# Two-layer graph network: the second layer's edges gathered in 17 tiles per 32 node groups in place of 9 per 16

## The edit

Four units (32 groups) now share 17 tiles, so there are 25 windows in place of 49, and 416 gathers in place of 440. Three tiles of a window are shared by neighbouring units; the last one, `(30, 2)`, ends at the window's border. A tile belongs to the unit in which it starts: 5, 4, 4 and 4 tiles for the four units of a window. A unit covers 13, 16, 16 and 16 tile-groups (14 and 14 before); each is one matmul and 128 columns of selection. The edge rows go to one ring of five units in place of a ring of four and a separate ring for shared tiles, and the selection matrices have a ring of four in place of five. The tables are still made in five rounds, with four tiles for 25 windows in a round in place of two for 49; their chain of borders has 17 links in place of nine. 18 one-element transfers fill the borders behind the last group.

```diff
 UG = 8
-UG2 = 2 * UG
-SPANS = ((0, 2), (1, 3), (3, 3), (4, 4), (6, 4), (8, 4), (10, 3), (12, 3), (14, 2))
+PW = 4
+UGW = PW * UG
+SPANS = ((0, 2), (1, 3), (3, 3), (5, 3), (6, 4), (8, 4), (10, 4), (12, 4), (14, 4), (16, 4), (18, 4), (20, 4), (22, 4),
+         (24, 4), (26, 4), (28, 4), (30, 2))
 PT = len(SPANS)
 UT = 5
 LB2 = 2
 XE2 = 8
 XS2 = 14
 FIRST = (4, 2)
-ROUNDS = -(-PT // 2)
-UPPER = 64
+R2 = 32
+ROUNDS = -(-PT // 4)
...
-    NP2 = NU2 // 2
+    NW = -(-NU2 // PW)
     NG2 = NU2 * UG
-    assert NU2 % 2 == 0 and XE2 % 2 == 0 and NP2 <= P and NG2 - 2 == GROUPS and NG2 - 2 == UN * NU - 1
-    assert SPANS[UT - 1][0] < UG < SPANS[UT - 1][0] + SPANS[UT - 1][1] and SPANS[UT - 2][0] + SPANS[UT - 2][1] <= UG <= SPANS[UT][0]
-    assert SPANS[PT - 1][0] >= UG2 - 2 and PT == 2 * UT - 1
+    LAST = GROUPS - (NW - 1) * UGW
...
-        idx2 = sb("idx2", [P, PT * NP2], u32)
-        plc2 = sb("plc2", [P, PT * NP2], f32)
-        small2 = sb("small2", [P, 67], f32)
+        idx2 = sb("idx2", [P, PT * NW], u32)
+        plc2 = sb("plc2", [P, PT * NW], f32)
+        small2 = sb("small2", [P, 99], f32)
...
-        rows2 = UPPER + NP2
-        ends2, from2, wrong2 = small2[0:rows2, 15:32], small2[0:rows2, 32:42], small2[0:rows2, 42:52]
-        minus2, width2, at2 = small2[0:rows2, 52:57], small2[0:rows2, 57:62], small2[0:rows2, 62:67].bitcast(i32)
+        rows2 = 3 * R2 + NW
+        quarters = [slice(R2 * h, R2 * h + R2 if h < 3 else rows2) for h in range(4)]
+        ends2, from2, wrong2 = small2[0:rows2, 15:48], small2[0:rows2, 48:66], small2[0:rows2, 66:84]
+        minus2, width2, at2 = small2[0:rows2, 84:89], small2[0:rows2, 89:94], small2[0:rows2, 94:99].bitcast(i32)
...
+            def inside(u, k):
+                return SPANS[k][0] < (LAST if u // PW == NW - 1 else UGW)
+
+            def owned2(u):
+                return [k for k in range(PT) if SPANS[k][0] // UG == u % PW and inside(u, k)]
+
             def tiles2(u):
-                return UT - u % 2 - (u == NU2 - 1)
+                return len(owned2(u))
 
             def spans2(u):
 
-                first = u % 2 * UG
+                first = u % PW * UG
                 found = []
-                for k in range(u % 2 * (UT - 1), u % 2 * (UT - 1) + UT - (u == NU2 - 1)):
-                    lo, hi = max(SPANS[k][0], first), min(SPANS[k][0] + SPANS[k][1], first + UG)
-                    found.append((k, lo - first, hi - lo, lo - SPANS[k][0]))
+                for k, (start, n) in enumerate(SPANS):
+                    lo, hi = max(start, first), min(start + n, first + UG)
+                    if lo < hi and inside(u, k):
+                        found.append((k, lo - first, hi - lo, lo - start))
                 return found
 
             def landed2(u):
                 first_layer = 16 * UE * len(range(u % XE2, NU, XE))
-                return first_layer + 16 * ((UT - u % 2) * (u // XE2) + tiles2(u))
+                return first_layer + 16 * (tiles2(u % PW) * (u // XE2) + tiles2(u))
...
-                    by = borders_d.rearrange("(r j) o -> r (j o)", j=UG2)
-                    for at in (0, UPPER):
-                        last = at + NP2 - 1
-                        sp.dma_start(ends2[at:last, 0:UG2], by[0:NP2 - 1, :]).then_inc(k_moved2, 16)
-                        sp.dma_start(ends2[at:last, UG2:UG2 + 1], by[1:NP2, 0:1], allow_slow_non_contiguous=True).then_inc(k_moved2, 16)
-                        sp.dma_start(ends2[last:last + 1, 0:UG2 - 1], by[NP2 - 1:NP2, 0:UG2 - 1]).then_inc(k_moved2, 16)
-                        for c in (UG2 - 1, UG2):
-                            sp.dma_start(ends2[last:last + 1, c:c + 1], by[NP2 - 1:NP2, UG2 - 2:UG2 - 1]).then_inc(k_moved2, 16)
+                    by = borders_d.rearrange("(r j) o -> r (j o)", j=UGW)
+                    for at in range(0, 4 * R2, R2):
+                        sp.dma_start(ends2[at:at + NW, 0:UGW], by[0:NW, :]).then_inc(k_moved2, 16)
+                        sp.dma_start(ends2[at:at + NW, UGW:UGW + 1], by[1:NW + 1, 0:1], allow_slow_non_contiguous=True).then_inc(k_moved2, 16)
...
+                        for n in range(UN * NU, NW * UGW + 1):
+                            sp.dma_start(borders_d[n:n + 1, :], borders[TU - 1:TU, TC - 1, UN - 1:UN]).then_inc(k_moved2, 16)
...
-                    for k in range(tiles2(u)):
-                        j = NP2 * (u % 2 * UT + k) + u // 2
-                        nc.gpsimd.indirect_dma_start(out=xe2_of(u)[:, k, :], out_offset=None, in_=x1_d,
+                    for e, k in enumerate(owned2(u)):
+                        j = NW * k + u // PW
+                        nc.gpsimd.indirect_dma_start(out=xe2_of(u)[:, e, :], out_offset=None, in_=x1_d,
...
-            WIDE = max(sum(n for k, g, n, c in spans2(u)) for u in (0, 1)) * P
-            EDGES = 4 * (UT - 1) * D
-            edge2 = spare[:, 0:EDGES].rearrange("p (u e d) -> p u e d", u=4, d=D)
-            sel2 = spare[:, EDGES:EDGES + 3 * WIDE].rearrange("p (u s) -> p u s", u=3)
-            shared2 = an[:, 0, 0:3, :]
-
-            SEL2 = 5
-            spare_sel = [sel2[:, k, :] for k in range(3)] + [sel[:, :, :, :].rearrange("p u e s -> p (u e s)"),
+            WIDE = max(sum(n for k, g, n, c in spans2(u)) for u in range(PW)) * P
+            EDGES = (PW + 1) * UT * D
+            edge2 = spare[:, 0:EDGES].rearrange("p (u e d) -> p u e d", u=PW + 1, d=D)
+            sel2 = spare[:, EDGES:EDGES + 2 * WIDE].rearrange("p (u s) -> p u s", u=2)
+
+            SEL2 = 4
+            spare_sel = [sel2[:, k, :] for k in range(2)] + [sel[:, :, :, :].rearrange("p u e s -> p (u e s)"),
                                                             selT[:, :, :, :, :].rearrange("p u e h s -> p (u e h s)")]
...
-                        for rows_, t in ((slice(0, UPPER), 2 * k), (slice(UPPER, rows2), min(2 * k + 1, PT - 1))):
-                            v.tensor_scalar(minus2[rows_, k:k + 1], col[rows_, 0:1], -float(UG2 * P),
-                                            float(UG2 * P * rows_.start - SPANS[t][0] * P), ALU.mult, ALU.add)
+                        for h, rows_ in enumerate(quarters):
+                            t = min(4 * k + h, PT - 1)
+                            v.tensor_scalar(minus2[rows_, k:k + 1], col[rows_, 0:1], -float(UGW * P),
+                                            float(UGW * P * rows_.start - SPANS[t][0] * P), ALU.mult, ALU.add)
                             v.memset(width2[rows_, k:k + 1], float(SPANS[t][1] * P))
...
-                        v.tensor_copy(at2[0:UPPER, :], from2[0:UPPER, 0:PT:2])
-                        v.tensor_copy(at2[UPPER:rows2, 0:ROUNDS - 1], from2[UPPER:rows2, 1:PT:2]).then_inc(k_borders, 1)
+                        for h, rows_ in enumerate(quarters):
+                            last = v.tensor_copy(at2[rows_, 0:len(range(h, PT, 4))], from2[rows_, h:PT:4])
+                        last.then_inc(k_borders, 1)
...
-                    n = min(2, PT - 2 * k)
-                    filled = slice(2 * NP2 * k, 2 * NP2 * k + NP2 * n)
+                    n = min(4, PT - 4 * k)
+                    filled = slice(4 * NW * k, 4 * NW * k + NW * n)
...
-                        to = edge2[:, u % 4, e, :] if e < UT - 1 else shared2[:, u // 2 % 3, :]
-                        last = a(to, xe2_of(u)[:, e, :], ACT.Relu, bias=nbias[:, j % 2, c:c + 1], scale=rstd[:, j % 2, c:c + 1])
+                        last = a(edge2[:, u % (PW + 1), e, :], xe2_of(u)[:, e, :], ACT.Relu, bias=nbias[:, j % 2, c:c + 1], scale=rstd[:, j % 2, c:c + 1])
...
-                        rows_ = shared2[:, u // 2 % 3, :] if k == UT - 1 else edge2[:, u % 4, k % UT, :]
+                        owner = u - u % PW + SPANS[k][0] // UG
+                        rows_ = edge2[:, owner % (PW + 1), owned2(owner).index(k), :]
```

More of the change, by code:

```diff
@@ L510, in gnn_two_layers @@
     NU2 = -(-GROUPS // UG)
-    NP2 = NU2 // 2
+    NW = -(-NU2 // PW)
     NG2 = NU2 * UG
-    assert NU2 % 2 == 0 and XE2 % 2 == 0 and NP2 <= P and NG2 - 2 == GROUPS and NG2 - 2 == UN * NU - 1
-    assert SPANS[UT - 1][0] < UG < SPANS[UT - 1][0] + SPANS[UT - 1][1] and SPANS[UT - 2][0] + SPANS[UT - 2][1] <= UG <= SPANS[UT][0]
-    assert SPANS[PT - 1][0] >= UG2 - 2 and PT == 2 * UT - 1
+    LAST = GROUPS - (NW - 1) * UGW
+    assert XE2 % PW == 0 and NW <= R2 and NG2 - 2 == GROUPS and NG2 - 2 == UN * NU - 1 and NU2 % PW == 2 and UG < LAST <= 2 * UG
+    assert all(first + n <= UG * (first // UG + 2) for first, n in SPANS) and SPANS[PT - 1][0] + SPANS[PT - 1][1] == UGW
     assert NU - (NQ - 1) * QU == 1 and P < REST < 2 * P
     tab_d = nc.dram_tensor("tab_d", (W, 3), f32, kind="Internal").ap()
-    borders_d = nc.dram_tensor("borders_d", (NG2 + UG2, 1), f32, kind="Internal").ap()
+    borders_d = nc.dram_tensor("borders_d", ((NW + 1) * UGW, 1), f32, kind="Internal").ap()
     scan_d = nc.dram_tensor("scan_d", (NU * UE, 4 * P), f32, kind="Internal").ap()
@@ L1093, in _ @@
                                      ).then_inc(k_moved2, 16)
```

(27 more changed lines are left out.)

## The program it belongs to

```python
def layer_1(x):                      # weighted messages, softmax of the scores over each node's edges
    h = relu(layernorm(x))
    c = concat([h[src], h[dst], relation_embedding[edge_type]]) @ W1 + b1
    b = leaky_relu(c @ w2, 0.01)
    alpha = exp(b - seg_max[dst]) / denom[dst]
    return x + leaky_relu(segment_sum(c * alpha[:, None], dst), 0.01)

def layer_2(x):
    h = relu(layernorm(x))
    agg = segment_sum(h[src], dst)
    deg = segment_sum(1, dst)
    return x + where(deg > 0, agg, h)
```

## Baseline

| | before |
|---|---|
| median of 3 runs | 1626.4 us (1626.22 to 1627.05) |
| profiled execution: time / span | 1628.97 / 1624.2 us |
| TensorE (PE) busy, mean granted clock | 83%, 0.93 |
| VectorE (DVE) busy | 92% |
| ScalarE (ACT) busy | 83% |
| GpSimd (POOL) busy | 70% |
| VectorE busy in 400 to 600 us (first layer) | 197.64 of 200 us |
| TensorE busy in 400 to 600 us (first layer) | 196.75 of 200 us |
| DMA share of 16 engines, 1100 to 1500 us (second layer) | 0.83, 222 GB/s |

### Its profile

How to read it: one execution, slowest core, us unless ns; L and a number is a source line. 1 busy time by engine, 2 the same in 40 slices (tenths; PEclk the granted TensorE clock), 3 DMA queues, 4 the chain that set the end, 5 groups by cost and what they waited for, 6 DMA issues and landing times.

```text
span 1624.2 us, 34191 instructions
## 1 busy us (share of the span) xinstructions
PE 1341.8 (83%) x11755; PEld 1297.7 (80%) x11755; DVE 1488.5 (92%) x4201; ACT 1341.8 (83%) x3524; POOL 1144.2 (70%) x994
## 2 busy tenths in 40 slices
PE   1489999999999999999999996367676676777766
PEld 0479999999999999999999995356666676766766
DVE  6669999999999999999999989599999999999996
ACT  0589999899989898898999992488888888888887
POOL 5678888777866777877787500777777777777772
PEclk9999999999999999999999999598889878787788
DMA  3565766666666666666676556288888888888864
GB/s 99 162 173 146 190 190 188 183 172 183 173 168 185 188 185 168 184 170 181 189 185 189 154 162 164 70 216 219 223 222 225 223 224 215 223 222 224 217 177 126
DMA packets 469364, 298.75 MB, mean 184 GB/s; under 512 B 35662, under 2 KB 438084, under 8 KB 469190
## 3 DMA queue, kind: packets, MB, share of 16 engines
q1 hardware_dynamic: 433942, 243.28, 54.1%
q0 software_dynamic: 35248, 53.28, 13.2%
HBM read 203.78 MB, written 104.34 MB: 190 GB/s over the span
## 4 chain that ended last, share of the span: by engine, by line
PE 32%; DVE 25%; POOL 23%; issue 10%; ACT 3%; DMA 3%; SPq 1%; DVEq 0%; ACTq 0%; POOLq 0%
POOL xe L1125 17%; DVE st L1230 6%; POOL xn L1125 6%; PE c_p L1625 4%; DVE sel L1339 4%; PE c_p L1626 4%; PE c_p L1628 3%; DVE lr L1446 3%; PE t_p L1613 3%; DVE ot L1326 2%; PE t_p L1612 2%; PE t_p L1611 2%; DVE xn L1456 2%; PE t_p L1608 2%; PE y_p L1643 2%
## 5 line engine op out<-in xcount | busy, mean ns | idle before, releaser
L1116 POOL DMA_INDIRECT xe<-in_x,idx_t x516 | 659.8, 1279 | 207.3 <-issue 142.6
L1125 POOL DMA_INDIRECT xe<-x_d,idx x332 | 337.8, 1018 | 133.7 <-issue 100.0
L1533 ACT ACTIVATE an<-xn,nbias,rstd 128x128 f32<-128x128 f32 x783 | 326.7, 483 | 3.0 <-DVE nbias L1264 3.0
L1230 DVE BATCH_NORM_STATS2 st<-xn 128x6 f32<-128x256 f32 x843 | 310.1, 413 | 10.2 <-DMA xn<-x_d,idx 5.4
L1536 ACT ACTIVATE ae<-xe,nbias,rstd 128x128 f32<-128x128 f32 x522 | 226.3, 482 | 0.0
L1625 PE MATMUL c_p<-w1a,th 128*128 128x129 f32 x1044 | 215.7, 288 | 0.0
L1626 PE MATMUL c_p<-w1b,th 128*128 128x129 f32 x1044 | 202.4, 276 | 0.0
L1339 DVE TENSOR_SCALAR sel<-row,plc_t,alpha 128x256 f32<-128x256 bf16 x522 | 196.1, 415 | 3.8 <-DVE alpha L1303 0.5
L1230 DVE BATCH_NORM_STATS2 st<-xe 128x6 f32<-128x256 f32 x446 | 174.3, 411 | 23.0 <-DMA xe<-x_d,idx 22.7
L1628 PE MATMUL c_p<-relk,ot 128*128 128x129 bf16 x1566 | 176.5, 221 | 0.0
L1626 PEld LDWEIGHTS c_p<-w1b,th 128*128 128x128 f32 x1044 | 159.2, 193 | 0.0
(11 more groups left out here) (254 smaller groups left out, 3763.2 us busy)
## 6 DMA issues: line engine op xcount, KB each, us to landing
xn<-in_x SPq DMA_DIRECT2D x130, 384.0 KB, 6.8
x_d<-xn SPq DMA_DIRECT2D x130, 384.0 KB, 7.6
xn<-x_d SPq DMA_DIRECT2D x194, 256.0 KB, 4.6
out<-xn SPq DMA_DIRECT2D x194, 256.0 KB, 3.2
plr<-place_d SPq DMA_DIRECT2D x65, 256.0 KB, 3.4
tyr<-types_d SPq DMA_DIRECT2D x65, 256.0 KB, 5.5
xe<-in_x,idx_t POOLq DMA_INDIRECT x522, 3.6
xe<-x_d,idx POOLq DMA_INDIRECT x332
```

Source lines behind the costliest of these rows:

```text
L1116: nc.gpsimd.indirect_dma_start(out=xe_of(u)[:, e, :], out_offset=None, in_=x, in_offset=bass.IndirectOffsetOnAxis(ap=idx_t[:, j:j + 1], ax ...
L1125: nc.gpsimd.indirect_dma_start(out=xe2_of(u)[:, k, :], out_offset=None, in_=x1_d, in_offset=bass.IndirectOffsetOnAxis(ap=idx2[:, j:j + 1], ...
L1230: return v.bn_stats(st[:, j % 2, c:c + 2, :].rearrange("p c t -> p (c t)"), rows_.rearrange("p r d -> p d r"))
L1533: a(an[:, u % 2, i, :], xs_of(u)[:, i, :], ACT.Relu, bias=nbias[:, j % 2, c:c + 1], scale=rstd[:, j % 2, c:c + 1])
```

## A guess before measuring

GpSimd's gather starts were taken to bound the second layer, with VectorE almost as long and next to bind. Terms -13 + 4, less 2 us of gain for matmul groups, gave about -7 us: 1619 us, range 1609 to 1631.

## Measured

Run time went down by 0.84%.

After the change the kernel takes 1613.17 us (median of 8 runs, 1611.66 to 1614.0), before 1626.49 us (8 runs beside them): a ratio of 0.9916 (95% interval 0.9906 to 0.9927), 13.3 us less. The profiled execution has a span of 1609.2 us, 15.0 us less; the profiled execution of the kernel before was itself 2.5 us above its median (1628.97 us), so single traces give a somewhat larger difference than the medians.

The account below looks back on a forecast made before the run.

Parts of the forecast that it names:

- the full 32 us: Second layer: what GpSimd alone would save by starting 24 fewer gathers at 1.32 us each; VectorE was forecast not to follow.
- The term of -13 us: Second layer: gain ends where VectorE's waits for gathers end, 8.8 us of each 400, 13 us over the 98 units.
- The term of +4 us for tables in the first layer: First layer, VectorE busy 98% or more: about 35 more small VectorE instructions for the tables give back about 4 us.
- The 2 us held back for longer matmul groups: Forecast's sum: 2 us less gain, for longer matmul groups behind each wait.
- The way to a slower kernel: TensorE returns sums late, VectorE waits 0.1 us more per unit; with first layer's 4 us, about 1640 us; slower 0.17.

## Looking back

### Why the prediction was right in its mechanism and short in size

**Main cause.** The kernel is 13.3 us faster (ratio 0.9916) because GpSimd starts 24 gathers less, at 1.32 us each, and VectorE, whose statistics waited for them, no longer waits. With the 24 gathers put back into the changed kernel the ratio was 1.0023, with 24 that fetch nothing 1.0022; with 24 left out of the unchanged kernel it was 0.9895. So what costs is the start of a gather on GpSimd, not its bytes.

**Why not the full 32 us: right.** The forecast said that VectorE, at 5.76 us of own work per unit against 5.94 us of GpSimd, would take over. The last gather came 28.9 us earlier, VectorE's last addition of sums to rows only 14.8 us. VectorE's waits for gathers after 1100 us went from 10.3 us to none. With 24 further gathers left out of the changed kernel GpSimd idled 34 us waiting for buffers and the kernel became only some 8 us faster; with 49 statistics instructions of VectorE left out instead it became some 15 us faster. What still idles VectorE after the change is, past 1100 us, 24.6 us of waits for ScalarE's `rstd`, 43 times; it was 25.7 us before.

**The term of -13 us: right in size, in part by luck.** It was read as VectorE's gather waits, 8.8 us of each 400, over the layer, with VectorE's own work unchanged. The stream of VectorE's additions, from the first to the last, got 11.8 us shorter, and that is the difference of two misses. With 24 gathers left out of the unchanged kernel it took 548.9 us, 15.1 us less than the 564.1 us before: fewer gathers were worth some 2 us more than the waits that had been counted, and why is not shown. After the change it took 552.3 us, so the rest of the change cost 3.4 us, where the forecast had nothing. (With the second layer unchanged, the stream took 564.1 and 563.8 us in two traces, so both figures are beyond scatter.) The forecast let one statistics instruction less, counted with its duration of 0.415 us, pay for the wider selections. Three in a row take 1.08 us in the timeline, which makes 0.33 us for each after the first; with 49 left out of the changed kernel the stream became 13.2 us shorter and 6.1 us of gather waits came back, which makes 0.39 us. Either leaves the wider selections partly unpaid; how the 3.4 us divide was not tried.

**The term of +4 us for tables in the first layer: the step that failed.** The forecast charged some 35 small VectorE instructions at 0.1 to 0.2 us and put nothing against them. In place of 4 us more, the first layer took 2.2 us less: 882.2 for 884.4 us between the first and the last of the small mask instructions that VectorE runs once per pair of units; the other four traces of kernels with the changed tables have 882.5 to 883.0 us, so it took 1.4 to 2.2 us less each time.

The trace has 38 such instructions more. Where they stand (445 to 596 us) the layer fell back by 1.2 us, with a gain of 1.2 us at the first window gather (at 528 us before, 531 us after) already inside, so they cost about 2.4 us, 0.06 us each; 140 of the kind put into the unchanged kernel cost 8.3 us, 0.06 each too. The layer won back more than that in a place that the forecast did not look at: the five window gathers, which bring in pieces of the sorted edge tables. Before, such a gather kept GpSimd for 2.4 to 2.6 us, and beside four of the five a VectorE instruction stood still. GpSimd and VectorE of the kernel before at the second window:

```profile
605.57 2.58 POOL L1135 DMA_INDIRECT spare<-tab_d,small  x1 [0.30 <-issue]
```

```profile
606.20 0.42 DVE L1316 TENSOR_SCALAR selT<-plr,col 128x416 f32<-128x416 bf16 x1
606.55 1.83 DVE L1317 TENSOR_SCALAR selT<-plr,col 128x512 f32<-128x512 bf16 x1
```

The same place after the change:

```profile
607.32 1.23 POOL L1143 DMA_INDIRECT spare<-tab_d,small  x1 [0.30 <-issue]
```

```profile
607.94 0.42 DVE L1323 TENSOR_SCALAR selT<-plr,col 128x416 f32<-128x416 bf16 x1
608.29 0.48 DVE L1324 TENSOR_SCALAR selT<-plr,col 128x512 f32<-128x512 bf16 x1
```

The selection took 1.83 us before and 0.48 us after. Measured at the mask instruction, the kernel after runs 1.74 us late just ahead of this window (605.12 against 603.38 us) and 0.40 us late just past it (612.39 against 611.99); ahead of the next window it is 0.77 us late, past it 0.57 us early. At the end of the layer it is 1.1 us early, having begun it 1.1 us late. So the term was about -2 in place of +4 us. That the window gathers gave this was read from the traces; no run changed them alone.

**The 2 us held back for longer matmul groups: not found.** TensorE held VectorE only at the two last additions, for 5.7 us (6.9 us before), with 9% more matmuls per unit. The way to a slower kernel (sums late from TensorE, 1640 us) did not occur: TensorE's busy time in 1100 to 1500 us was 281 us, as before (283). The clock that this way took from the trace before, 0.83, did not stay either: it was 0.90 in the same stretch after the change.

**The sum.** With the terms at their measured size, the traces have -12 us in the stream of additions and -2 us in the first layer. Another -2 us lie between the first gather and the first addition, which the forecast did not have: 39.3 us before, 37.1 us after, and 37.0 us in the unchanged kernel with 24 gathers left out, so they seem to go with the gathers too. Less the 1.1 us by which this execution began the first layer later, that is the 15.0 us of the traces. The medians differ by 13.3 us, as the profiled execution before was 2.5 us above its median. The forecast of 7 us less fell short by 6 us, as much as the term for the tables missed; the smaller misses happen to cancel.

### What to carry to other kernels

Where an engine starts gathers back to back, count starts, not bytes: here an empty one took 1.00 to 1.01 us of GpSimd, a full one 1.03. When two engines are nearly level, the gain ends where the other one's waits end, and that is read from its waits, not from a difference of paces per unit: a lead that the faster engine has at the start counts for the whole layer. Where instructions of an engine overlap in the timeline, price small ones by the distance of their starts, not by their duration. And compare two traces from a common mark on, not from zero: here their starts alone scattered by up to 2.7 us.

### What the runs showed of the hardware

The window gathers (1536 bytes per row) kept GpSimd for 2.40 to 2.58 us, once 3.44 us, in the three kernels that gather on 113 partitions, and for 1.05 to 1.24 us in the five that gather on 121, five times in each kernel. They also took longer to land, before and after:

```profile
DMA to landing us min/median/max: 11.5/14.4/16.6
DMA to landing us min/median/max: 4.4/5.7/8.2
```

All three kernels on 113 partitions have medians of 14.4 to 15.1 us, so the slow gathers were slow on the DMA's side too. What the number of partitions, or another difference of the tables, has to do with it was not tried.

Beside a long one a selection of VectorE stretched until GpSimd was done: from 606.55 to 608.38 us beside a gather from 605.57 to 608.15 us. The Trainium skill, "SBUF — State Buffer", section "Who interferes with whom", says that a VectorE `tensor_scalar` in a 2-port mode and a GpSimd instruction exclude each other from a shared pair of ports, and that whichever issues first has it for its whole instruction. The stretched selection agrees in kind, and no trace shows the mode in which an instruction ran: another `tensor_scalar` (0.42 us, at 606.20 us) ran at full speed inside the same gather.

Gathers were also a little slower in the changed kernels: 1.018 us in the mean before, 1.031 us in the changed kernel with 440 of them, which is about 6 us and can account for its ratio of 1.0023 in place of 1.0. The wider selections are a possible cause; no run tried it.
